# Last-row turns, weight load, last output halves and output pieces rescheduled in a two-layer attention kernel

### Which function is being tuned?

```python
# layer 0 on GN(x): gated s, non-local attention over all 4096 tokens
s = xf * sigmoid(mean * cfc[:, 0] + std * cfc[:, 1])
theta, phi, g = theta_w @ s + theta_b, phi_w @ s + phi_b, g_w @ s + g_b   # 128 channels
attn = softmax(theta.T @ phi, axis=-1)                                    # 4096 x 4096
x = x + s + out_w @ (g @ attn.T) + out_b
# layer 1 on GN(x): linear attention, 8 heads of 32
q, k, v = split(w_qkv @ t)
q = softmax(q, over the head's channels) * scale; k = softmax(k, over tokens); v = v / n
y = w_out @ (context(k, v) applied to q) + b_out
x = x + (y - mean(y)) * rsqrt(var(y) + eps) * g                           # over channels
```

### What was edited?

- A last-row cell is turned in the step of its exponents, not one later.
- Layer 1's weights are loaded after all sends, not after the send of cell 125 of 128. A float32 copy of `wout` is loaded ahead of them.
- The last two output halves are one float32 matmul per 128 channels, on the unsplit `rb`, instead of three matmuls on split parts; the first half goes two steps earlier and its statistics behind the last weighing.
- Output block 6 is split one step later and its residual part four steps later; the last residual part goes from step 126 to 138.
- Filler matmuls (`keep_clock`): four in each of six steps become one in each of three; two of 14 and two of 6 go.
- In the output stage, squares of piece i come ahead of the inverse deviation of piece i-1, the mean's matmul behind the whole product of the next piece, and the last turn of q behind piece 1.

```diff
-    LAST_AFFINE_AT, LAST_SUMS_AT = 126, 136
-    WEIGHTS_AT = CELLS - 3
-    SPLIT_AT = (139, 141)
-    HALF_HIGH_AT, HALF_LOW_AT, HALF_OUT_AT = 136, 137, 141
+    LAST_AFFINE_AT, LAST_SUMS_AT = 138, 136
+    SPLIT_AT = (140, 141)
+    HALF_OUT_AT = 139
+    NL_LAST_AT, AFFINE_LAST_AT = 129, 134
...
-    IDLING, IDLING_STEPS = 4, 6
+    IDLING, IDLING_STEPS = 1, 3
...
+    def flips(self, s):
+        early = [n for n in self.behind(s, self.FLIP_LAG) if n < CELLS - ROW_CELLS]
+        return early + [n for n in self.behind(s, self.EXP_LAG) if n >= CELLS - ROW_CELLS]
+    def steps_of(self, first, last):
+        return [first + b * BLOCK for b in range(NCK - 2)] + [last]
...
-            if n == self.WEIGHTS_AT:
-                for w in range(CELLS - self.RING, CELLS - self.RING + 2):
-                    sp.wait_ge(*self.sent(w))
-                load_weights()
...
         sp.wait_ge(sh.scored, CELLS)
+        sp.dma_start(self.wout_f[:], wout[:, :]).then_inc(self.wout_loaded, 16)
+        for n in range(CELLS - self.RING, CELLS - self.RING + 2):
+            sp.wait_ge(*self.sent(n))
+        load_weights()
...
         def output_half(h):
-            pe.wait_ge(self.nlh_ready, NCK + h)
+            pe.wait_ge(self.weighed, UNITS - 1 + h)
             if h == 0:
+                pe.wait_ge(self.wout_loaded, 16)
                 pe.wait_ge(self.rb_ready, UNITS)
                 pe.wait_ge(self.res_done, KT * (NCK - 1))
-                pe.matmul(psM[:, k, half], self.wout_h[:, w], self.nl_h[:, h, :], start=True, stop=False)
-                pe.matmul(psM[:, k, half], self.wout_l[:, w], self.nl_h[:, h, :], start=False, stop=False)
...
-                pe.matmul(psM[:, k, half], self.wout_h[:, w], self.nl_l[:, h, :],
-                          start=False, stop=True).then_inc(self.out_mm, 1)
+            for k in range(KT):
+                pe.matmul(psM[:, k, h * UNIT:(h + 1) * UNIT], self.wout_f[:, k * P:(k + 1) * P], self.rb[:, h, :],
+                          start=True, stop=True).then_inc(self.out_mm, 1)
...
-            for n in self.behind(s, self.FLIP_LAG):
+            for n in self.flips(s):
                 flip(n)
...
-            if s == self.HALF_LOW_AT:
-                out_low_half(0)
-        residual_half(0)
+            if s == self.HALF_OUT_AT + 1:
+                residual_half(0)
         weigh(UNITS - 1)
-        out_low_half(1)
+        half_stats(0)
         residual_half(1)
+        half_stats(1)
...
# layer 1, TensorE
-                if i > 0 and o == 1:
-                    var(i - 1)
+                if i == 1 and o == 1:
+                    var(0)
...
+            y_prod(i)
             if i == 1:
                 q_turn(self.LAST, 1)
-            y_prod(i)
+            if i > 1:
+                var(i - 1)
...
# layer 1, ScalarE (VectorE: squares and z_and_y in the same order)
             if i == 1:
+                inverse_deviation(0)
+            square(i)
+            if i == 1:
                 q_high(self.LAST, 1)
-            if i > 0:
+            if i > 1:
                 inverse_deviation(i - 1)
-            square(i)
```

More of the change, by code:

```diff
@@ L140, in __init__ @@
         self.x_last = sb("x_last", [P, KT, CK])
-        sb("x_last_pad", [P, 2, CK])
+        self.wout_f = sb("wout_f", [P, C])
+        sb("wout_pad", [P, 2 * CK - C])
         self.wout_h = sb("wout_h", [P, C], F32R)
@@ L191, in __init__ @@
         self.wout_step = sem("wout_step")
+        self.wout_loaded = sem("wout_loaded")
         self.phi_mm = sem("phi_mm")
@@ L413, in pool @@
             prob_low(m)
-            b, at = divmod(m - (self.NL_AT - self.LEAD), BLOCK)
-            if at == 0 and 0 <= b < NCK - 1:
-                out_low(b)
+            if m + self.LEAD in self.steps_of(self.NL_AT, self.NL_LAST_AT):
+                out_low((m + self.LEAD - self.NL_AT) // BLOCK)
     def pe(self, pe):
@@ L553, in output_half @@
         def output_half(h):
-            pe.wait_ge(self.nlh_ready, NCK + h)
+            pe.wait_ge(self.weighed, UNITS - 1 + h)
             if h == 0:
+                pe.wait_ge(self.wout_loaded, 16)
                 pe.wait_ge(self.rb_ready, UNITS)
                 pe.wait_ge(self.res_done, KT * (NCK - 1))
-            half = slice(h * UNIT, (h + 1) * UNIT)
             for k in range(KT):
-                w = slice(k * P, (k + 1) * P)
-                pe.matmul(psM[:, k, half], self.wout_h[:, w], self.nl_h[:, h, :], start=True, stop=False)
-                pe.matmul(psM[:, k, half], self.wout_l[:, w], self.nl_h[:, h, :], start=False, stop=False)
-            pe.wait_ge(self.nll_ready, NCK + h)
-            for k in range(KT):
-                w = slice(k * P, (k + 1) * P)
-                pe.matmul(psM[:, k, half], self.wout_h[:, w], self.nl_l[:, h, :],
-                          start=False, stop=True).then_inc(self.out_mm, 1)
+                pe.matmul(psM[:, k, h * UNIT:(h + 1) * UNIT], self.wout_f[:, k * P:(k + 1) * P], self.rb[:, h, :],
+                          start=True, stop=True).then_inc(self.out_mm, 1)
         pe.wait_ge(sh.consts, N_CONSTS)
@@ L605, in pe @@
         output_half(1)
-        keep_clock(pe, psO[:, 0, 0:P], sh.grp[:], sh.ident[:], 14)
+        keep_clock(pe, psO[:, 0, 0:P], sh.grp[:], sh.ident[:], 12)
     def act(self, act, weights_high):
@@ L684, in out_high @@
             act.activation(self.nl_h[:], self.rb[:], ACT.Copy).then_inc(self.nlh_ready, 1)
[L686 to L690, removed]
         def last_residual_part():
@@ L731, in act @@
         for s in range(CELLS + self.LEAD):
-            b, at = divmod(s - self.NL_AT, BLOCK)
-            if at == 0 and 0 <= b < NCK - 1:
-                out_high(b)
+            if s in self.steps_of(self.NL_AT, self.NL_LAST_AT):
+                out_high((s - self.NL_AT) // BLOCK)
             for what, c in self.between(s - 1):
@@ L744, in act @@
                 inverse_copy(u)
-            b, at = divmod(s - self.AFFINE_AT, BLOCK)
-            if at == 0 and 0 <= b < NCK - 1:
-                residual_part(b)
+            if s in self.steps_of(self.AFFINE_AT, self.AFFINE_LAST_AT):
+                residual_part((s - self.AFFINE_AT) // BLOCK)
             if s == self.LAST_AFFINE_AT:
                 last_residual_part()
-            if s == self.HALF_HIGH_AT:
-                out_high_half(0)
             if s in self.SPLIT_AT:
                 weights_high(self.SPLIT_AT.index(s))
-        out_high_half(1)
     def dve(self, dve, xs):
@@ L900, in prob_low @@
             tt(p, p.bitcast(F32), high.bitcast(F32), ALU.subtract).then_inc(self.pl_late, 1)
[L902 to L906, removed]
         def residual_half(h):
@@ L915, in residual_half, with half_stats @@
                 tt(xs[:, k, at], psM[:, k, half], self.x_last[:, k, half], ALU.add).then_inc(self.res_done, 1)
+        def half_stats(h):
+            at = slice((NCK - 1) * CK + h * UNIT, (NCK - 1) * CK + (h + 1) * UNIT)
             for k in range(KT):
@@ L1299, in pe @@
         pe.wait_ge(self.w_loaded, 32)
-        keep_clock(pe, ps[:, 0, 0:C], sh.grp[:], self.wf[:, 0, 0:C], 6)
+        keep_clock(pe, ps[:, 0, 0:C], sh.grp[:], self.wf[:, 0, 0:C], 4)
         pe.wait_ge(self.wh_ready, KT)
@@ L1685, in dve @@
             if i == 1:
+                z_and_y(0)
+            squares(i)
+            if i == 1:
                 q_low(self.LAST, 1)
-            squares(i)
-            if i > 0:
+            if i > 1:
                 z_and_y(i - 1)
```

### What does the profiler show before the change?

How to read it: one execution, slowest core, us unless ns; L and a number is a source line. 1 busy time by engine, 2 the same in 40 slices (tenths; PEclk the granted TensorE clock), 3 DMA queues, 4 the chain that set the end, 5 groups by cost and what they waited for, 6 DMA issues and landing times. The chain is left out here.

```text
span 572.8 us, 9344 instructions; the slowest of 8 cores (567.5 to 572.8 us)
## 1 busy us (share of the span) xinstructions
PE 533.7 (93%) x3288; PEld 476.3 (83%) x3288; DVE 467.2 (82%) x737; ACT 392.8 (69%) x602; POOL 342.9 (60%) x193
## 2 busy tenths in 40 slices
PE   0799999999999999999999999999998899999883
PEld 0677888999999999989999998999998889887762
DVE  4655889989799889879879988988978689788556
ACT  4434688878868877887877887787886445444453
POOL 6440018788978978978888897898850223333000
PEclk9999999999999999999999999999999799999998
DMA  8300688898888879878978878887778705322103
GB/s 228 102 2 0 205 259 190 209 230 197 201 201 228 226 172 251 227 164 238 233 176 233 223 194 206 216 232 175 227 213 200 242 3 82 64 38 48 27 19 128
DMA packets 114479, 96.06 MB, mean 168 GB/s; under 512 B 38272, under 2 KB 105472, under 8 KB 114432
## 3 DMA queue, kind: packets, MB, share of 16 engines
q1 hardware_dynamic: 114432, 95.46, 65.2%
HBM read 16.26 MB, written 8.39 MB: 43 GB/s over the span
## 5 line engine op out<-in xcount | busy, mean ns | idle before, releaser
L409 POOL TENSOR_TENSOR pT<-pT,ph 128x1024 fp32r<-128x1024 f32 x92 | 221.1, 2411 | 87.4 <-ACT ph L670 87.2
L861 DVE TENSOR_SCALAR_CACHE_REDUCE cells<-psA 128x1024 f32<-128x1024 f32 x128 | 154.3, 1206 | 35.2 <-PE psA L428 30.5
L871 DVE STREAM_TRANSPOSE cells<-cells 128x1024 f32<-128x1024 f32 x128 | 158.3, 1237 | 3.5 <-ACT cells L617 3.5
L670 ACT ACTIVATE ph<-pT 128x1024 fp32r<-128x1024 f32 x104 | 110.3, 1060 | 59.6 <-PE psO L515 43.6
L617 ACT ACTIVATE cells<-cells,nm 128x1024 f32<-128x1024 f32 x128 | 145.8, 1139 | 3.5 <-DVE nm L866 3.4
L513 PE MATMUL psO<-ph,gT_h 128*128 128x256 f32 x512 | 129.9, 286 | 3.2 <-ACT ph L670 3.2
L515 PE MATMUL psO<-ph,gT_l 128*128 128x256 f32 x512 | 129.2, 285 | 0.0
L513 PEld LDWEIGHTS psO<-ph,gT_h 128*128 128x128 f32 x512 | 98.6, 193 | 8.0 <-ACT ph L670 3.4
L424 PE MATMUL psA<-phi_h,th 128*128 128x512 f32 x256 | 103.2, 403 | 1.5 <-DVE phi_l L828 0.9
L515 PEld LDWEIGHTS psO<-ph,gT_l 128*128 128x128 f32 x512 | 98.6, 192 | 4.5
L428 PE MATMUL psA<-phi_l,th 128*128 128x512 f32 x256 | 100.5, 393 | 0.0
(11 more groups left out here) (200 smaller groups left out, 778.2 us busy)
## 6 DMA issues: line engine op xcount, KB each, us to landing
pT<-cells SPq DMA_DIRECT2D x512, 128.0 KB, 2.7
cells<-in_x SPq DMA_DIRECT2D x8, 512.0 KB, 10.1
xr<-in_x SPq DMA_DIRECT2D x7, 512.0 KB, 5.2
l_kT<-l_ke SPq DMA_DIRECT2D x28, 128.0 KB, 3.1
th_d<-th_out SPq DMA_DIRECT2D x6, 512.0 KB, 3.9
th<-th_d SPq DMA_DIRECT2D x6, 512.0 KB, 5.1
x_d<-xr SPq DMA_DIRECT2D x6, 512.0 KB, 4.0
l_xs<-x_d SPq DMA_DIRECT2D x6, 512.0 KB, 8.8
```

The source lines that it names most:

```text
L409: ins = pool.tensor_tensor(p, p.bitcast(F32), high.bitcast(F32), ALU.subtract)
L670: ins = act.activation(self.ph[:, m % 2, :, :].rearrange("p k (a q) -> p a k q", q=QB), self.turned(u, at).bitcast(F32), ACT.Copy)
L861: ts_(self.cell(n), self.score_tile(n), 1.0, None, ALU.mult, ALU.max, accum_out=self.mx[:, r % 2, c:c + 1]).then_inc(self.evaced, 1)
L871: dve.transpose(self.cell(n), self.cell(n)).then_inc(self.flipped, 1)
```

### How fast was the old version?

| | |
|---|---|
| time, median of 3 runs | 575.12 us (574.26 to 632.73) |
| the profiled execution's own time | 574.52 us |
| its span, slowest core | 572.8 us (cores 567.5 to 572.8) |
| TensorE busy | 533.7 us, 93% |
| VectorE busy | 467.2 us, 82% |
| ScalarE busy | 392.8 us, 69% |
| GpSimd busy | 342.9 us, 60% |

### What happened to the run time?

Change in run time: -0.88%.

| | before | after |
|---|---|---|
| time, median | 574.26 us | 569.85 us |
| ratio of times, 95% interval | | 0.9912 (0.9891 to 0.9933), about 5.0 us less |
| span of the profiled execution, slowest core | 572.8 us | 567.2 us |
| TensorE, VectorE, ScalarE busy | 533.7, 467.2, 392.8 us | 528.2, 465.8, 391.1 us |

The times of before in this table were taken again beside those of after. The medians are over all five executions of each, of which one before and two after were in a slower state; the ratio compares the fast ones alone, hence 5.0 us.

What follows compares the result with a forecast made beforehand. Bounds: TensorE full (4.00 of 4.00 us) with VectorE, partly filler, then starved by the late last-but-one cell. About 8 us there, 3 us in the output stage and some tenths made 11 us: 564.0 us, range 559.5 to 569.5.

Steps and rivals of the forecast that it cites:

- overlapped output pieces: Output stage: three waits of 1.94 us for the mean's matmul go (5.8 us), until VectorE's passes bind; counted 3 us.
- the last row: Around the hand-over, last score row: waits, low clock and filler go, less a slower output half; about 8 us left.
- a wait for a landing: Last row: ScalarE's 4.32 us wait for the late last-but-one cell was expected to go.
- the clock: Last row: the low clock of 0.50 after ScalarE's wait was expected to go with it, worth another 2 us.
- a wait on GpSimd: Last row: output block six goes one step back, which frees a 1.73 us wait on GpSimd.
- the fillers: Last row: 21 of 24 filler calls go, 5.5 us by their rows; VectorE is full beside them, so 1 us counted.
- the float32 half: End of the last row: saves two splits, multiplies more slowly, stands where TensorE waits for the inverse; 1 us taken off.
- The earlier turn: Last row: each cell turned straight behind its exponents, no longer behind a weighing; part of removing the 4.32 us wait.
- this danger: Last row without filler: the clock falls throughout, 2.6 us per step over sixteen steps, time near 580 us; slower had chance 0.03.
- The weights' move: Last row: the weights' megabyte no longer loads ahead of the last sends; part of removing the 4.32 us wait, unpriced alone.
- The start of layer 1: Before layer 1's first projection: fewer fillers there give some tenths of a us.

### Why was the prediction wrong?

The change made the kernel about 5.0 us faster (ratio 0.9912, interval 0.9891 to 0.9933); 11 us were forecast, and 569.85 us lies just above the range of 559.5 to 569.5. The way was right, the size was not.

**Main cause of the gain: the overlapped output pieces.** With this part alone the kernel ran at 0.9934, 3.8 us less; the output stage fell from 28.5 to 24.8 us on the mean core. Squares of one piece run while TensorE forms the mean of the piece before, and the logarithm's wait of 1.94 us, in the pieces of 512 tokens, fell to 0.37 us or less. The prediction took three waits of 1.94 us, capped them by VectorE's passes and counted 3 us: right mechanism, a little low.

**The step that failed: the last row.** The prediction summed about 8 us there (4.3 for a wait for a landing, 2 for the clock, 1.7 for a wait on GpSimd, 1 for the fillers, less 1 for the float32 half). The stretch from the last score matmul to the last weighing took 34.9 us before and 35.0 us after. The step that broke is the one from that landing wait to the clock: the wait went, another took its place, and the low clock did not go but grew, from 2.6 to 6.4 us a core at 0.50 (1.2 GHz, the lower of the clock's two levels). On the mean core TensorE had one gap of over 1 us in the row before, of 2.1 us, where it waited for that landing. After, it had two, of 3.5 us behind the new wait and of 2.3 us ahead of the float32 half, and on seven of eight cores the clock fell at one of them or at both. With the fillers back the first gap was gone and the time at 0.50 was 1.3 us a core; with the half two steps later the second was gone and it was 2.6 us. On cores that kept the full clock the row took 33.3 to 33.8 us before and 31.3 us after (one core). At half clock the same output half took 2.04 us in place of 1.03, so an estimate from these numbers is that half of the added 3.8 us, 1.9 us, was lost to the clock. That is about the 2 us that the row gained where the clock held. Term by term:

- "I expect the 4.32 us wait to go, and the low clock with it." The wait was for the last-but-one cell, 126, whose sends landed beside the weights' load. With that load moved they landed 2.6 us after issue in place of 4.2, and the wait fell to nothing. It was 3.3 us on the mean core, though; 4.32 us was the slowest core's. The new wait is for the last row's first cell, 124. SyncE's queue issues the cells' DMAs one after another, some 0.6 us each and four to a cell, and was 1.8 to 5.1 us behind when that cell was turned. So the cell was turned 4.9 us sooner and landed 1.0 us sooner, while ScalarE reached it 3.7 us sooner and waited 2.9 us (1.5 to 4.1) for it. TensorE's next work, output block six, needs a copy that ScalarE makes behind that wait. The prediction followed the turn and the weights, and not the queue between them.
- In a sentence of the Trainium skill (DMA: Bandwidth & Descriptors, section "Issuing engines are not separate DMA queues"), DMAs started by several engines run on the same 16 DMA engines, and starting them on several saves only the issuing time. With the last row's sends issued from GpSimd's queue, cells 125 and 126 agree: their first send came 0.3 us after the turn in place of 1.9 and 1.1 us, and they landed no sooner after issue (2.8 and 2.7 us against 2.7 and 2.6). The time did not fall with it, since cell 127, sent beside the weights and the stored blocks, took 6.4 us to land on the mean core in place of 2.7.
- The earlier turn was read from the last cell's row and credited to the row. With the turns a step later again the kernel lost 2.8 us. The row's first high part was then no later, but the last cell, 127, landed 3.5 us later. Cells 124 to 126 are turned 2.9, 1.9 and 1.1 us before the queue takes them on the mean core, so for them the early turn could bring little.
- The wait on GpSimd, 1.73 us, went on every core. What it brought was not measured alone: the high parts behind it ran into the wait for cell 124.
- Fillers: 1 us was counted for their removal. With them back the ratio was 0.99, not told apart from 0.9912. They had kept TensorE from standing empty ahead of output block six. At full clock they cost about 2 us (33.5 us for the row with them, 31.3 without, on one core). So the removal was worth something and the clock took it back. The prediction had named this danger, for the whole row and at 580 us; it came true for a part of the row. (Its own terms, half of 2.6 us over sixteen steps, are 21 us on top of 564, nearer 585.)
- The float32 half: 1 us was taken off. Its early place cost 2.9 us: with the half at step 141 the kernel ran at 0.9861. The prediction named the wait for the inverse, but not that a residual part of 1.5 us had been put ahead of the inverse on ScalarE, nor that TensorE would run at half clock behind the gap.
- Residual parts: not priced at all. At steps 134 and 138 they stand between high parts that TensorE waits for; with both at their old steps the kernel ran at 0.9883, 1.7 us faster by ratios whose intervals overlap a little, and the row took 33.0 us.

So the row's gains were spent inside the row: what the early last turn brought (2.8 us when undone) stands against the half's place (2.9 us) and the residual parts (1.7 us), and the fillers' removal against the clock. These prices were taken one at a time, hold part of the clock's price each, and do not add up. The weights' move was not undone by itself, so its share of the time is open. That bulk loads beside a send delay its landing is shown twice: before the change for cell 126 (4.2 us against 2.6 and 2.7 for the two cells ahead of it), and with the second queue for cell 127.

**The start of layer 1** was rightly put at some tenths: last weighing to first projection fell from 8.0 to 7.1 us, and 0.4 us of that came back in the stretch behind it (77.8 to 78.2 us).

### What carries over to other kernels?

Before counting a wait as gone, follow the queue that serves it: a DMA queue that issues without a gap decides when data lands, however early they are made ready, so compare the turn's end with the send's issue. Work that a change moves must be priced at its new place, in each engine's program order; here 1.5 us on ScalarE and one early matmul group on TensorE cost the row more than they brought. Fillers cannot be priced by their own time alone: ask what TensorE does in the time they leave, and what clock it is then granted. And read a wait on all cores before it enters a sum; here the slowest core's was 4.32 us and the mean 3.3 us. A serial chain whose engines are all partly idle, such as the output stage, is the surer gain, as its waits can be read and counted.

### What did the runs show of the hardware that was not expected?

- A DMA of 128 KB took SyncE's queue 605 ns at the median to issue (543 to 1434), so 2.5 us a cell, as long as its landing (2.7 us).
- A float32 half is four instructions for 256 columns and 256 outputs, 1.03 us at full clock and 2.04 us in the slow stretch. The same half on split parts took six, over 0.9 us of the trace before (453.85 to 454.72). The float32 form saves the splits on the other engines, and no time on TensorE.
- Two gaps of 2.1 and 2.3 us on TensorE were followed by half clock on one core (6.8 us at 0.50 in the row) and not on another (none); the row took 34.1 and 31.3 us.
- The same 128 KB sends took 2.6 to 2.7 us to land by themselves, and 4.2 and 6.4 us beside bulk loads.
